# Depthwise block and neighbour-graph block on one core: gathers by channel chunk, the edge convolution in quarters of the array, the MLP step in halves and quarters

### What does this kernel compute?

```python
# block 1: depthwise 7x7, layer norm over channels, MLP 24 -> 96 -> 24, residual
h = conv_general_dilated(x, conv_w, padding=3, feature_group_count=24) + conv_b
h = (h - mean_c(h)) * rsqrt(var_c(h) + 1e-5) * ln_g + ln_b
h = gelu(h @ w1 + b1) @ w2 + b2
x = h * layer_scale + x
# block 2: per 8x8 window, k nearest of its 64 nodes, edge convolution, max
y = (x . fc1_w + fc1_b) * fc1_s + fc1_t
nodes = windows(y)                              # 64 nodes of 24 channels
idx = top_k(-dist(normalised nodes), 9)         # the node itself and 8 others
feat = concat(x_i, x_j - x_i)                   # 48 channels
h = max_k(gelu((feat . ew + eb) * es + et))     # 48 channels out
out = (unwindow(h) . fc2_w + fc2_b) * fc2_s + fc2_t + x
```

### What was edited?

Five parts belong together.

1. **Gather.** Gather t handles channel chunk t of all four groups. The result rows are groups, so `y2` becomes a copy of `yb` with two images on 64 partitions, twice (`load_y2`: 16 DMAs an iteration, eight for each half u, each half as soon as it is made).
2. **node_terms.** Three calls in place of six. A call is eight products of 64 rows by 32 columns of the array: four groups, and two row halves, of which one makes the neighbour term in bank 5 and the other the self term in bank 7. They stand in slots 1, 2 and 6. `take_qs` takes both banks.
3. **fc2.** Twelve products of 64 by 64, all in slot 4, in place of five full products in slots 4 and 5.
4. **fc1** for iteration i+2: both products in slot 5; `make_y` moves up by half a slot, `square_y` stands earlier in slot 6; `spread_xa` of half 1 moves to the middle of slot 3 on ACT and `take_xb` of half 1 ahead of the `slot` copy.
5. **MLP step.** `expand` makes the middle third in two column halves and the outer thirds, whose weights fill 64 rows each, in four quarters of the array. `variance` works on blocks of 128 positions in two column halves, the order of a step is `turn_std`, `centre` (now four steps ahead), `variance`, `contract`, `expand`; gelu takes the middle third first. DVE does the residual last.

```diff
-LB = L // NBLK
+LB = 128
...
-        QS_AT = (((), (0,)), ((1,), (2,)), ((3,), (4,)), ((), ()), ((), ()), ((), ()), ((), (5,)))
+        FC1_BANKS = (6, 7)
+        QS_AT = (((), ()), ((0,), ()), ((), (1,)), ((), ()), ((), ()), ((), ()), ((), (2,)))
...
-                sp.wait_ge(s["y_done"], 2 * (i + 1))
                 for u in range(2):
-                    for t in range(T):
-                        sp.dma_start(y2[32 * u:32 * u + 32, b, t, :, :], yb[32 * t:32 * t + 32, b, u, :, :]
-                                     ).then_inc(y2_in[b], 16)
-                    sp.dma_start(y2[64 + 32 * u:96 + 32 * u, b, :, :, :].rearrange("c t w i -> c t (w i)"),
-                                 yb[96:128, b, u, :, :].rearrange("c w i -> c (w i)").unsqueeze(1).broadcast_to([32, T, L])
-                                 ).then_inc(y2_in[b], 16)
+                    sp.wait_ge(s["y_done"], 2 * i + (u + 1))
+                    for g in range(G):
+                        for h in range(2):
+                            sp.dma_start(y2[64 * h + 32 * u:64 * h + 32 * u + 32, b, g, :],
+                                         yb[32 * g:32 * g + 32, b, u, :, :].rearrange("c w i -> c (w i)")
+                                         ).then_inc(y2_in[b], 16)
...
                 act.wait_ge(ctr_d, m + 1)
+                at_least(act, var_d, m)
...
-                    last = mm(bank[0:LB, 2, G * k:G * k + G], sq[:, LB * k:LB * k + LB], P("mean4"), start=True, stop=True)
+                    for half in range(2):
+                        a = min(LB * k + 64 * half, L - 64)
+                        last = mm(bank[64 * half:64 * half + 64, 2, G * k:G * k + G], sq[:, a:a + 64], P("mean4"),
+                                  start=True, stop=True)
...
-                for t in range(3):
-                    at_least(pe, gelu_d, 3 * (m - 1) + (t + 1))
-                    mm(bank[:, 3 + t, 0:L], w1g[:, t, :], hn[:, r % 2, :], start=True, stop=True).then_inc(mm1_d, 1)
+                for c in range(2):
+                    last = mm(bank[64 * c:64 * c + 64, 4, 0:L], w1g[:, 1, 64 * c:64 * c + 64], hn[:, r % 2, :],
+                              start=True, stop=True)
+                last.then_inc(mm1_d, 1)
+                for k, t in ((0, 0), (64, 2)):
+                    for c in range(2):
+                        last = mm(bank[64 * c:64 * c + 64, 3 + t, 0:L], w1g[k:k + 64, t, 64 * c:64 * c + 64],
+                                  hn[k:k + 64, r % 2, :], start=True, stop=True)
+                last.then_inc(mm1_d, 2)
...
-                for t in ts or range(2 + gp):
-                    last = mm(bank[:, 6 + gp, 0:L], f2[:, 2 * gp + t, :],
-                              og[:, b, t, :, :, :].rearrange("p r w c -> p (r w c)"), start=t == 0, stop=t == 1 + gp)
-                if t == 1 + gp:
-                    last.then_inc(s["fc2_mm"], 1)
...
+                for t in range(T):
+                    for h in range(2):
+                        for gp in range(2):
+                            last = mm(bank[64 * h:64 * h + 64, 6 + gp, 0:L],
+                                      f2[64 * gp:64 * gp + 64, t, 64 * h:64 * h + 64],
+                                      og[64 * gp:64 * gp + 64, b, t, :, :, :].rearrange("p r w c -> p (r w c)"),
+                                      start=t == 0, stop=t == T - 1)
+                last.then_inc(s["fc2_mm"], 2)
...
-                mm(bank[:, 5, 0:L], wqs[:, e // T, e % T, :], y2[:, b, e % T, :, :].rearrange("p w i -> p (w i)"),
-                   start=True, stop=True).then_inc(s["qs_mm"], 1)
+                for g in range(G):
+                    for h, bk in ((0, 5), (1, 7)):
+                        last = mm(bank[32 * g:32 * g + 32, bk, 0:L], wqs[64 * h:64 * h + 64, t, :],
+                                  y2[64 * h:64 * h + 64, b, g, :], start=True, stop=True)
+                last.then_inc(s["qs_mm"], 1)
...
-                        g, c = (t, q) if q < NCH else (T, t)
                         last = mm(bank[32 * q:32 * q + 32, (k + t) % 2, :],
-                                  pb[:, k, part, g, c, :, :].rearrange("p u o -> p (u o)"),
-                                  onehot[:, k, g, :, :].rearrange("p k i -> p (k i)"), start=part == 0, stop=part == 2)
+                                  pb[:, k, part, q, t, :, :].rearrange("p u o -> p (u o)"),
+                                  onehot[:, k, q, :, :].rearrange("p k i -> p (k i)"), start=part == 0, stop=part == 2)
```

196 lines of the change are left out of this document (95 added, 101 removed).

### Where does the old version spend its time?

How to read it: one execution, slowest core, us unless ns; L and a number is a source line. 1 busy time by engine, 2 the same in 40 slices (tenths; PEclk the granted TensorE clock), 3 DMA queues, 4 the chain that set the end, 5 groups by cost and what they waited for, 6 DMA issues and landing times.

```text
span 2035.2 us, 47073 instructions
## 1 busy us (share of the span) xinstructions
PE 1882.2 (92%) x16042; PEld 872.5 (43%) x16042; DVE 1504.8 (74%) x5840; ACT 1057.6 (52%) x2574; POOL 782.7 (38%) x463
## 2 busy tenths in 40 slices
PE   5997999999888999999999999999999999999996
PEld 2443555555433444444444444444444444444432
DVE  4222223222249999999998999999999999999997
ACT  0001444444445666666665666666666666656663
POOL 3001444444413343444443444444444444434432
PEclk9998999999969999999998999999999999999998
DMA  7884233333310111111111111111111111111100
GB/s 143 149 146 97 75 90 93 100 93 94 98 32 24 38 38 38 38 38 38 38 38 38 38 38 38 38 38 38 38 38 38 38 35 40 38 38 26 26 21 15
DMA packets 154565, 111.62 MB, mean 55 GB/s; under 512 B 117504, under 2 KB 144384, under 8 KB 154240
## 3 DMA queue, kind: packets, MB, share of 16 engines
q1 hardware_dynamic: 154368, 109.04, 21.9%
HBM read 57.61 MB, written 32.11 MB: 44 GB/s over the span
## 4 chain that ended last, share of the span: by engine, by line
PE 68%; DVE 17%; ACT 10%; issue 3%; SPq 1%; DMA 1%; POOL 0%; POOLq 0%; ACTq 0%
PE bank L1088 14%; DVE red L806 8%; PE bank L890 8%; PE bank L941 6%; PE bank L1018 5%; PE bank L1043 5%; PE bank L949 5%; DVE onehot L793 4%; PE bank L915 3%; PE bank L1059 3%; PE bank L1028 3%; PE bank L1052 2%; PE bank L988 2%; PE bank L981 2%; PE bank L924 2%
## 5 line engine op out<-in xcount | busy, mean ns | idle before, releaser
L806 DVE TENSOR_REDUCE red<-bank 128x64 f32<-128x512 f32 x1176 | 757.2, 689 | 100.7 <-PE bank L1088 91.0
L535 ACT CAST pb<-bank 64x192 bf16<-64x192 f32 x1176 | 367.5, 313 | 416.8 <-PE bank L1059 391.6
L1088 PE MATMUL bank<-onehot,pb 128*32 128x512 bf16 x7056 | 511.6, 397 | 7.6 <-DVE red L806 7.5
L378 POOL TENSOR_TENSOR hq<-red,arena 128x384 f32<-128x384 f32 x196 | 220.0, 1123 | 379.0 <-DVE red L806 377.5
L359 POOL TENSOR_TENSOR rs<-ve,mhalf 112x16 f32<-112x16 f32 x56 | 162.4, 2899 | 350.7 <-DVE ve L712 350.7
L793 DVE TENSOR_SCALAR onehot<-slot 128x256 bf16<-128x256 bf16 x1568 | 251.0, 240 | 0.0
L1088 PEld LDWEIGHTS bank<-onehot,pb 128*32 128x32 bf16 x7056 | 136.9, 97 | 182.9 <-issue 96.2
L890 PE MATMUL bank<-arena,toep 120*120 120x448 f32 x384 | 161.1, 581 | 21.4 <-DVE arena L644 21.4
L1028 PE MATMUL bank<-arena,wqs 128*128 128x448 f32 x336 | 170.9, 593 | 9.6 <-DMA arena<-yb 6.0
L370 POOL TENSOR_TENSOR rn<-nv,mhalf 128x28 f32<-128x28 f32 x28 | 134.6, 4805 | 114.4 <-DVE nv L765 79.6
L785 DVE MATCH_REPLACE8 marked<-t,bank 128x64 bf16<-128x64 f32 x784 | 160.5, 223 | 0.0
(11 more groups left out here) (93 smaller groups left out, 2511.2 us busy)
## 6 DMA issues: line engine op xcount, KB each, us to landing
x_d<-x1o SPq DMA_DIRECT2D x28, 448.0 KB, 2.8
ht<-x_d SPq DMA_DIRECT2D x28, 448.0 KB, 3.7
arena<-in_x SPq DMA_DIRECT2D x24, 392.0 KB
ht<-conv_d SPq DMA_DIRECT2D x112, 84.0 KB
xt<-in_x SPq DMA_DIRECT2D x112, 84.0 KB
xt<-x_d SPq DMA_DIRECT2D x112, 84.0 KB
arena<-yb SPq DMA_DIRECT2D x168, 56.0 KB, 2.0
arena<-yb SPq DMA_DIRECT2D x56, 168.0 KB, 2.7
```

The lines of the kernel that those rows point to most:

```text
L378: nc.gpsimd.tensor_tensor(hq[:, :, :, :], red[:, k, :, :, :], qs[:, b, :, wx, :].unsqueeze(1).broadcast_to([128, 2, T, NN]), ALU.add).then ...
L535: last = nc.scalar.copy(pb[64 * u:64 * u + 64, k, part, :, :, u, :], src[64 * u:64 * u + 64, :, :, :])
L806: nc.vector.tensor_reduce(red[:, k, h, t, :], src, axis=mybir.AxisListType.X, op=op).then_inc(s["red_done"], 1)
L1088: last = mm(bank[32 * q:32 * q + 32, (k + t) % 2, :], pb[:, k, part, g, c, :, :].rearrange("p u o -> p (u o)"), onehot[:, k, g, :, :].rear ...
```

### How long did it take before?

| what | us |
|---|---|
| median of three runs | 2036.62 |
| the profiled execution | 2036.98 |
| its span, first to last instruction | 2035.2 |
| convolution and start of the MLP, 0 to 209 | 209.0 |
| MLP, 209 to 551.6 | 342.6 |
| passage into the graph block, to 588 | 36.4 |
| graph block, 27 iterations, to 1978.4 | 1390.4 |
| last iteration and end | 56.8 |

### Faster or slower?

Faster: a run takes 2.6% less time than it did.

The changed kernel takes **1982.51 us** (median of 4 runs, 1978.33 to 1985.21); the kernel before took 2036.24 beside it (4 runs, 2034.37 to 2038.4). The ratio is **0.974**, 95% interval 0.972 to 0.976: 53.7 us less where 87.6 less was forecast. The profiled execution after has 1984.85 us and a span of 1983.1 us, 52.1 less than the span before.

The account below looks back on a forecast made before the run. PE was taken to bound the MLP, and PE or DVE the graph block, changing by slot. MLP 48, graph block 38 and end 2 make 88 us off 2036.98, forecast 1949 us, range 1900 to 2000.

Parts of the forecast that it names:

- MLP step: MLP stage: one step falls from 6.14 to 5.29 us, times 56 steps, 48 us less.
- row halves ran side by side: `expand` and `fc2`: products on different rows overlap; the rival that they queue gave 2053 us, 9%.
- The rival in which the clock keeps falling: Graph block, slot 0: `norm` itself keeps the clock falling, iteration 51.3 us, time 1981 us; chance 15%.
- into and out of the last transpose, which has 64 rows: MLP step: two of five changes of array shape, put at 0.08 us each.
- Changes of the clock: Graph block, slot 0: clock falls in one iteration of four, at 2.7 us, so 0.7 us an iteration.
- Slots: Graph block: seven slots sum to 49.4 us, 50.1 with the clock against 51.5 before; 38 us less over 27 iterations.
- Slots 3, 4 and 6: Graph block: 7.2 us as before, 7.45 instead of 7.33 with `fc2` whole before the second gather, and 6.52.
- Slot 5: Graph block: second `fc1` waits for `fc2_leave`, which ends at about 5.0 us; slot 7.1 instead of 6.79 us.
- Slot 1: Graph block: one `node_terms` call instead of two, DVE busy throughout, 6.95 us as before.
- Slot 2: Graph block: POOL's `xa` against `mx` and the masks decides between 6.52 and 8.15 us; 7.2 taken.
- The passage: MLP to graph block: copies 4.9 us later, three calls 5.8 less, a waiting store about 1; sum 0.
- The end: End of the kernel: five products in 6.81 us become three rounds with one more evacuation behind, 2 us less.

Follow-up runs that it names:

- late_square: The changed kernel with `square_y` put back at the end of ACT's slot 6: 2039.02 us, ratio 1.000 to the kernel before.

### Why was the prediction right, and where it was too large?

The direction and the mechanism held: PE's work in the MLP step became shorter, row halves ran side by side, the clock stayed up in slot 0 (26 of 27). The time fell inside the range, 33 us above the forecast, and 7 to 10 of the 53.7 us gained are luck, from the first convolution. The rival in which the clock keeps falling had given 1981, nearly the time measured; the trace rules it out all the same, since the clock is 1.00 in 26 of the 27 slots 0. By terms:

- **MLP step, 48 forecast, 26 measured in the table.** The step came out at 5.61 for 5.29, 0.32 over. `contract` and `variance` came out as summed (1.54 and 0.49, together 2.03; 1.50, 0.45 and one change of 0.08). `expand` in side-by-side pieces took 1.76 for 1.50 and two changes, 0.10 over. The step that failed is "into and out of the last transpose, which has 64 rows", put at 0.08 a change from the row of `contract`: `turn_std` and `centre` took 1.82 for 0.39, 1.05 and 0.16, 0.22 over, and the short block's two changes cost 0.29 more than a full block does. With that block made full the step was 5.32, but that this is near the 5.29 is chance: without those two changes the sum's own terms give 5.13. I had one price for every change, taken from a change between full rows and column halves, and used it for a short transpose between full ones. The rest of the miss is the count: 50 steps run in full, not 56, and 50 x 0.52 is 26. The last five, of unequal length, give another 2.2, but ahead of the first `contract`, where one more `centre` stands now, 4.8 us more go by, a term that I put at nothing. With 0.8 more behind the last `contract`, 22.5 are left at `halfsq`.
- **Changes of the clock, 0.7 us an iteration allowed for, 0 measured** behind the first iteration, which lost 3.9 us by a clock that was down when it began. The reason given, that `norm` no longer waits, was right, and stronger than I put it: `late_square` shows that this one moved square decides over the whole of the net gain, though its own wait is longer than that of before. I gave 15% to the case that `norm` itself brings the clock down; with the wait gone it never did.
- **Slots, 49.4 forecast, 50.76 measured.** Slots 3, 4 and 6 came within 0.25 (6.97, 7.56, 6.53 for 7.2, 7.45, 6.52). Slot 5 was 7.73 for 7.1: the wait was foreseen, but the leave ended 5.36 instead of 5.0 into the slot, and `fc1` behind it took 0.95 instead of 0.75. The 5.0 was a misreading of the earlier trace rows: I took the leave to wait for its product, but before the change it already followed ACT's `slot` copy within 0.06 us, so there was nothing to win. The copy's row of before is `1249.37 0.37 ACT L582 CAST slot<-bank 128x256 bf16<-128x256 f32 x1`; it ends at 1249.74, and the leave starts at 1249.80. Slot 1 was 7.35 for 6.95: I took it over from before because DVE was full, and didn't ask what POOL's `hq` would meet there. Slot 2 was 7.50, between its two ends, for 7.2. What the new gathers, `node_terms` and `fc2` are worth one by one, no run separates.
- **The passage, 0 forecast, 0.1 more measured** from the first product of `halfsq` on; most of the table's 3.6 are MLP work on the other side of its border. The sixteen copies were put at 9.8 us and took 10.14; the first call comes 4.1 us later for it, with 6.45 us of waiting for the last of them (4.9 forecast), the three calls take 7.8 instead of 14.6 (5.8 less forecast), and 2.8 us more go by between them and slot 0. What those are stays open.
- **The first convolution, not in the sum, 9.8 less.** For 7.1 us of it at least it isn't an effect of the change, but of a race of POOL's clears with DVE's copies that each build may win or lose. Without the 9.8 us the profiled gain would have been 42 us; with the clears moved in both kernels the gain in time is 47.9.

The end brought 0.7 for 2.
